# Three of four up-projection blocks of the second feed-forward moved between the last scores of an attention layer

### What does this kernel compute?

```python
x = x + 0.5 * _L0_ffn_ref(_layernorm(x, axis=-1), W1, b1, W2, b2, scale)
x = x + _L0_attn_ref(_layernorm(x, axis=-1), w_attn, b_attn, w_proj, b_proj)
x = x + 0.5 * _L0_ffn_ref(_layernorm(x, axis=-1), W1, b1, W2, b2, scale)

def _L0_ffn_ref(x, W1, b1, W2, b2, scale):      # B, S, D, H = 4, 512, 128, 512
    lt = jax.lax.dynamic_slice_in_dim(x, 1, 16, axis=1)
    even, odd = lt[:, ::2, :], lt[:, 1::2, :]
    m1 = (even[:, :4, :, None] * odd[:, :4, None, :]).reshape(Bx, Hx, Dx)
    m2 = (even[:, 4:, :, None] * odd[:, 4:, None, :]).reshape(Bx, Dx, Hx)
    h = jnp.einsum('bsd,hd->bsh', x, W1) + scale * jnp.einsum('bsd,bhd->bsh', x, m1) + b1
    h = jax.nn.gelu(h, approximate=False)
    return jnp.einsum('bsh,oh->bso', h, W2) + scale * jnp.einsum('bsh,boh->bso', h, m2) + b2
```

### What was edited?

In the second feed-forward (f = 1), blocks 0, 1 and 2 of the first up projection are issued behind score chunks 4, 6 and 8 of the attention's last step, into banks 0, 3 and 2; block 3 goes to bank 1 behind the product with V. The other up projections use banks 4, 5, 6 and 3. The first two Gelus come ahead of the evacuation of the last product with V. On TensorE the down projections of sequences 0 and 1 move between the steps of the last sequence's attention projection; on VectorE the first up weights come ahead of the second normalisation, and the residuals and weights are interleaved anew.

```diff
--- before.py
+++ after.py
@@ -328,7 +328,7 @@
 
             if at_end(b, j, what):
 
-                return [(mT_ok, NQ) if (j, what) == (QUADS - 1, "Y") else (s_max, S_CHUNKS * NQ)]
+                return [(gelu_done, HB * B + 1) if (j, what) == (QUADS - 1, "Y") else (s_max, S_CHUNKS * NQ)]
             n = turn(j, what)
             step = b + (j + later(what)) // QUADS
             while True:
@@ -376,6 +376,23 @@
         def split_k(eng, b, steps=range(3)):
             split(eng, b, kf, kp, kr, k_split, 4, steps)
 
+        def t_bank(f, b):
+
+            return PS[:, 6, :] if (f, b) == (1, 1) else t_ps[f]
+
+        def h_bank(g, i):
+
+            last = {B: (0, 3, 2, 1), B + 1: (4, 5, 6, 3), B + 2: (4, 5, 6, 3), B + 3: (4, 5, 6, 3)}
+            return PS[:, last[g][i], :] if g in last else h_ps[:, i, :]
+
+        def h_before(g, i):
+
+            if g == B:
+                return 0
+            if g == B + 1:
+                return HB * B + 2 if i == HB - 1 else 0
+            return HB * (g - 1) + i + 1
+
         def tiles(t, b):
             return t[:, bass.ds(b * NT, NT), :]
 
@@ -658,14 +675,14 @@
 
             def x_for_ffn(f, b):
                 g = B * f + b
-                x_transposed(ln(2 * f, b), t_ps[f], xT[:, g % 2, :], h_done, HB * (g - 1))
-
-            def gelu(g):
+                x_transposed(ln(2 * f, b), t_bank(f, b), xT[:, g % 2, :], h_done, HB * (g - 1))
+
+            def gelu(g, parts=range(HB)):
 
                 need(act, ffn2_done, g - 1)
-                for i in range(HB):
+                for i in parts:
                     act.wait_ge(h_done, HB * g + i + 1)
-                    act.activation(hT[:, g % 2, i, :], h_ps[:, i, :], ACT.Gelu, bias=b_cols[:, i:i + 1]
+                    act.activation(hT[:, g % 2, i, :], h_bank(g, i), ACT.Gelu, bias=b_cols[:, i:i + 1]
                                    ).then_inc(gelu_done, 1)
 
             def qk(b):
@@ -743,13 +760,14 @@
             x_for_ffn(1, 0)
             attention(B, [1])
             x_for_ffn(1, 1)
+            gelu(B, (0, 1))
             y_out(B - 1, 3)
-            gelu(B)
+            gelu(B, (2, 3))
             gelu(B + 1)
+            x_for_ffn(1, 2)
             proj_rows(B - 1)
-            x_for_ffn(1, 2)
+            gelu(B + 2)
             x_for_ffn(1, 3)
-            gelu(B + 2)
             gelu(B + 3)
 
 
@@ -781,21 +799,32 @@
                 if (kind, b) == (2, 0):
 
                     pe.wait_ge(s_max, S_CHUNKS * NQ)
-                bank = tq_ps[b] if kind == 1 else t_ps[kind // 2]
+                if (kind, b) == (2, 1):
+
+                    pe.wait_ge(exp_done, E_CHUNKS * (NQ - 1) + 8)
+                if (kind, b) == (2, 2):
+
+                    pe.wait_ge(gelu_done, HB * B + 3)
+                bank = tq_ps[b] if kind == 1 else t_bank(kind // 2, b)
                 for i in range(NT):
                     last = pe.transpose(bank[:, i * P:(i + 1) * P], xn[:, b, i, :], ident[:, :])
                 last.then_inc(t_done, 1)
 
-            def up(f, b):
+            def up(f, b, parts=range(HB)):
                 g = B * f + b
                 pe.wait_ge(xT_ok, ln(2 * f, b) + 1)
                 if f == 1 and b == 0:
 
+                    pe.wait_ge(mT_ok, NQ)
+                if f == 1 and b == 1:
+
                     pe.wait_ge(exp_done, E_CHUNKS * NQ)
-                for i in range(HB):
-                    need(pe, gelu_done, HB * (g - 1) + i + 1)
+                for i in parts:
+                    need(pe, gelu_done, h_before(g, i))
+                    if g == B and i == HB - 1:
+                        pe.wait_ge(y_norm, PAIRS - 1)
                     pe.wait_ge(w1_ok, HB * g + i + 1)
-                    pe.matmul(h_ps[:, i, :], w1e[:, g % 2, i * P:(i + 1) * P], xT[:, g % 2, :]).then_inc(h_done, 1)
+                    pe.matmul(h_bank(g, i), w1e[:, g % 2, i * P:(i + 1) * P], xT[:, g % 2, :]).then_inc(h_done, 1)
 
             def down(f, b, parts=range(HB)):
 
@@ -952,13 +981,15 @@
             PARTS = {"V": pv, "M": max_transposes, "Y": y_transposes,
                      "YT": proj_transposes, "PROJ": proj}
 
-            def attention(b, steps=range(QUADS)):
+            def attention(b, steps=range(QUADS), between={}):
                 for j in steps:
                     for what in STEPS[j]:
                         at, part = back(b, j, later(what)), what.rstrip("0123456789")
                         if part == "S":
                             if at or back(b, j, 2):
                                 scores(at, back(b, j, 2), int(what[1:]))
+                            if (j, what) in between:
+                                between[j, what]()
                             continue
                         if at is None:
                             continue
@@ -1014,23 +1045,25 @@
 
             attention(B, [0])
             transposes(2, 0)
-            attention(B, [1])
+            attention(B, [1], {(1, "S4"): lambda: up(1, 0, (0,)), (1, "S6"): lambda: up(1, 0, (1,)),
+                               (1, "S8"): lambda: up(1, 0, (2,))})
             pv(B - 1, 3, 0)
             pv(B - 1, 3, 1)
             pv(B - 1, 3, 2)
             transposes(2, 1)
             pv(B - 1, 3, 3)
             pv(B - 1, 3, 4)
-            up(1, 0)
+            up(1, 0, (3,))
+            up(1, 1)
             y_transposes(B - 1, 3)
-            up(1, 1)
+            transposes(2, 2)
+            down(1, 0)
             proj_transposes(B - 1)
-            transposes(2, 2)
+            down(1, 1, (0, 1))
             proj(B - 1)
-            down(1, 0)
-            down(1, 1)
+            down(1, 1, (2, 3))
+            up(1, 2)
             transposes(2, 3)
-            up(1, 2)
             down(1, 2)
             up(1, 3)
             down(1, 3)
@@ -1233,20 +1266,24 @@
             ln_statistics(2, 1, x2_sb)
             normalised(2, 0, x2_sb)
             ln_statistics(2, 2, x2_sb)
+            up_weights(1, 0)
             normalised(2, 1, x2_sb)
+            normalise(B - 1, 1)
             normalised(2, 2, x2_sb)
-            normalise(B - 1, 1)
-            weights(1, 0)
-            weights(1, 1)
+            up_weights(1, 1)
+            down_weights(1, 0)
+            down_weights(1, 1)
             normalise(B - 1, 3)
+            residual(1, 0, x2_sb, x_sb)
+            weights(1, 2)
             proj(B - 1)
             dve.wait_ge(x2_ok, B)
             ln_statistics(2, B - 1, x2_sb)
+            residual(1, 1, x2_sb, x_sb)
             normalised(2, B - 1, x2_sb)
-            for b in range(B):
-                residual(1, b, x2_sb, x_sb)
-                if b + 2 < B:
-                    weights(1, b + 2)
+            weights(1, B - 1)
+            residual(1, 2, x2_sb, x_sb)
+            residual(1, B - 1, x2_sb, x_sb)
 
 
 _INS = ['L0_attn_x', 'L0_attn_w_attn', 'L0_attn_b_attn', 'L0_attn_w_proj', 'L0_attn_b_proj', 'L0_ffn_W1', 'L0_ffn_b1',
```

### Where does the old version spend its time?

The page is one execution under the profiler, slowest core; times in us unless marked ns, Lnnn a source line. Parts: engine busy times, 40 slices in busy tenths (PEclk is TensorE's granted clock), DMA queues, the critical chain, the costliest instruction groups (busy, mean ns, idle before and its releaser), DMA issues.

```text
span 232.8 us, 5961 instructions
## 1 busy us (share of the span) xinstructions
PE 203.7 (87%) x1734; PEld 106.4 (46%) x1734; DVE 194.2 (83%) x776; ACT 143.3 (62%) x255; POOL 106.0 (46%) x211
## 2 busy tenths in 40 slices
PE   0597999988956998998899999999998999999993
PEld 0457668465412332433343433434334344479663
DVE  4889969708799989999999999999999998837611
ACT  2262463624136877887769778688887796840540
POOL 3534314102948758777644355246442686403000
PEclk9999999999975579999999999999999999999999
DMA  6653200754344502551211122022200023202411
GB/s 186 165 180 94 93 0 0 244 161 139 131 143 150 185 13 69 178 189 53 71 54 44 43 69 70 2 69 68 70 2 2 1 91 109 79 3 47 137 45 45
DMA packets 21055, 20.33 MB, mean 87 GB/s; under 512 B 2086, under 2 KB 19884, under 8 KB 21036
## 3 DMA queue, kind: packets, MB, share of 16 engines
q1 hardware_dynamic: 20208, 19.57, 26.8%
q10 hardware_dynamic: 828, 0.53, 0.8%
HBM read 12.52 MB, written 7.37 MB: 85 GB/s over the span
## 4 chain that ended last, share of the span: by engine, by line
PE 57%; DVE 20%; issue 8%; DMA 5%; POOL 4%; SPq 2%; ACT 2%; DVEq 0%; POOLq 0%; ACTq 0%
PE PS L924 13%; PE PS L866 11%; DVE PS L1159 10%; PE PS L820 10%; PE PS L798 7%; PE PS L890 6%; DVE nmax L1159 4%; DMA x_sb<-in_L_attn_x 2%; PE PS L949 2%; PE PS L786 2%; PE PS L908 2%; DVE xn L1067 1%; DMA k_rows<-kp 1%; PE PS L845 1%; SPq L416 1%
## 5 line engine op out<-in xcount | busy, mean ns | idle before, releaser
L1159 DVE CUSTOM_DVE_ANT_0 PS<-PS,causal 128x512 f32<-128x512 f32 (+3 forms) x256 | 116.0, 529 | 9.6 <-PE PS L866 9.4
L709 ACT ACTIVATE PT<-PS 128x512 f32<-128x512 f32 x160 | 86.5, 597 | 19.3 <-PE PS L890 18.0
L866 PE MATMUL PS<-kb,qb 48*128 48x512 bf16 (+3 forms) x256 | 56.0, 323 | 6.8 <-DVE nmax L1159 3.9
L594 POOL TENSOR_SCALAR_AFFINE_SELECT PT<-PT 128x512 f32<-128x512 f32 x64 | 39.5, 639 | 44.3 <-ACT PT L709 44.0
L890 PE MATMUL PS<-qb,kb 51*128 51x128 bf16 (+3 forms) x256 | 54.5, 315 | 1.4 <-DMA qb<-nmaxT 1.1
L924 PE MATMUL PS<-PT,v_st 128*32 128x256 f32 (+2 forms) x640 | 51.2, 397 | 2.1 <-ACT yT_raw L723 1.7
L866 PEld LDWEIGHTS PS<-kb,qb 48*128 48x128 bf16 x256 | 18.8, 97 | 44.2 <-DVE nmax L1159 28.1
L1159 DVE DVE_READ_ACCUMULATOR2_ANT nmax<- 128x1 f32 x256 | 36.3, 142 | 0.0
L507 POOL TENSOR_TENSOR rstd<-var_eps,mhalf 128x4 f32<-128x4 f32 x12 | 12.4, 1035 | 46.8 <-DVE var_eps L1057 46.7
L820 PEld LDWEIGHTS PS<-w2e,hT 128*128 128x128 f32 x256 | 30.0, 192 | 2.0 <-issue 1.8
L820 PE MATMUL PS<-w2e,hT 128*128 128x128 f32 x256 | 30.6, 275 | 0.0
(11 more groups left out here) (92 smaller groups left out, 194.7 us busy)
## 6 DMA issues: line engine op xcount, KB each, us to landing
even_bc<-even_rows SPq DMA_DIRECT2D x8, 512.0 KB, 3.6
qb<-q_rows SPq DMA_DIRECT2D x32, 96.0 KB, 2.3
kb<-k_rows SPq DMA_DIRECT2D x32, 96.0 KB, 2.4
q_rows<-qp SPq DMA_DIRECT2D x4, 384.0 KB, 2.6
k_rows<-kp SPq DMA_DIRECT2D x4, 384.0 KB, 3.0
x_sb<-in_L_attn_x SPq DMA_DIRECT2D x4, 256.0 KB, 5.7
q_rows<-qp SPq DMA_DIRECT2D x4, 256.0 KB, 2.9
k_rows<-kp SPq DMA_DIRECT2D x4, 256.0 KB, 3.1
```

Of the source, the lines that this page charges most:

```text
L594: pool.affine_select(out=part, in_=part, compare_op=ALU.is_ge, fill=0.0, base=0, pattern=[[0, 4], [1, P]], channel_multiplier=-1).then_inc ...
L709: act.activation(PT[:, j % 2, c * 512:(c + 1) * 512], e_bank(j, c), ACT.Exp).then_inc(exp_done, 1)
L866: return pe.matmul(dst, rows_of(qb, hh, j, ROWS)[:, i * P:w], rows_of(kb, hh, j, ROWS)[:, 0:w])
L1159: return dve.tensor_tensor_reduce(out=src, in0=src, in1=causal[:, T - src.shape[1]:T], scale=-1.0, scalar=-NEG, op0=ALU.add, op1=ALU.min, ...
```

### How long did it take before?

| what | value |
|---|---|
| time, median of 3 runs | 233.79 us (233.51 to 234.94) |
| the profiled execution's own time | 234.53 us |
| span of its trace | 232.8 us |
| TensorE (PE) busy | 203.7 us, 87% |
| VectorE (DVE) busy | 194.2 us, 83% |
| ScalarE (ACT) busy | 143.3 us, 62% |
| GpSimd (POOL) busy | 106.0 us, 46% |
| 190.0 to 196.0 us: PE, DVE, ACT busy | 6.00, 5.51, 5.04 us |
| 201.0 to 206.4 us: PE, DVE, ACT busy | 5.02, 2.04, 4.78 us |
| 214.5 to 229.2 us: PE, DVE, ACT busy | 14.67, 5.54, 6.10 us |

### What happened to the run time?

Change in run time: +2.6%.

The changed kernel took 240.85 us (median of 238.68 to 243.02) against 233.69 us before: a ratio of 1.026, with a 95% interval of 1.018 to 1.034. By the medians of all executions it is slower by 7.2 us, by the ratio by 6.1 us; that it is slower is clear, that it is slower by more than 2% is not. The time lies outside the range of the prediction. The other three took 238.68, 239.80 and 241.90 us with mean granted TensorE clocks of 0.964, 0.964 and 0.954. The one of 241.90 us is the profiled one; its span is 240.2 us against 232.8 before.

The account below looks back on a forecast made before the run. TensorE was taken to bound the stretch from the last group's scores to the last down projection, so only its idle time counts: 1.2 + 0.8 + 0.2 - 0.3 - 0.3 = +1.6 us, 235.4 us, range 233.3 to 236.8.

Parts of the forecast that it names:

- both stops that it priced: TensorE's waits for w1e: 1.2 us ahead of up block 0, and 0.8 plus 0.2 us ahead of the last up projection.
- The first up block would wait 1.2 us for its weights: Up block 0 behind score chunk 4, near 191.9, needs w1e, whose even rows land near 192.8; TensorE stands still 1.2 us.
- Up blocks hide 0.3 us in waits for ScalarE: Inside the last exponentials some matmul time really waits for ScalarE; up blocks of 0.86 us each hide 0.3 us.
- The last up projection would wait 1.0 us: Before the last up projection: 10.1 us chain against 9.3 us of TensorE work, 0.8 us, plus 0.2 for VectorE's third weights.
- Won 0.3 us: Between the second up projection's end and the attention projection's release, a down projection fills 0.3 us of TensorE idle time.
- The rival that the prediction named: Matmul ends hide real exponential waits, three blocks (2.6 us) run for nothing, even_bc in time: 231.7 us; no separate chance given.

### Why was the prediction wrong?

The prediction was 235.4 us, 1.6 us slower, with 236.8 as the end of its range; measured were 240.85 us, 7.2 us slower by the medians and 6.1 us by the ratio of 1.026. The side was right, and both stops that it priced are there. The step that failed is its view of the three up blocks between the last exponentials: it counted them as a gain of 0.3 us, and it put at nothing the cover that they gave at their old place and the clock behind a stop. In the trace the two stops that were priced are 3.5 us of the loss, and what was priced at nothing or as a gain is 3.9 us.

The main cause of the measured outcome is the place of these three up blocks: with the blocks put back in one piece behind the last product with V and all else of the new order kept, the kernel took 235.64 us beside 234.8 for the kernel before, a ratio of 1.004 in place of 1.026. That is 5.2 of the 6.1 us. What remains is the last up projection's wait for its weights, less what the new order wins: with that wait removed as well (weights formed from W1 alone, so that nothing waits for the even rows) the kernel took 233.73 us beside 234.2, a ratio of 0.997.

Point by point:

- **The first up block would wait 1.2 us for its weights: right mechanism, too small.** The trace shows a stop of 1.71 us. The even rows were issued at 189.54 and landed 3.81 us later, where the estimate (near 192.8 for an issue at 189.24) allowed 3.6, and the first block could start only at 193.98.
- **The clock behind a stop: not in the prediction.** In the profiled execution the granted clock went from 1.00 to 0.50 (1.2 GHz) behind that stop, and the stretch from the first up block to the last product with V took 7.70 us. With the first sequence's weights formed without the even rows, and so no stop, it took 6.12 us, and with the stop filled by two spare up blocks 5.93 us, both at a clock of 1.00. So about 1.6 us there. In the trace of another run, which kept this stop (1.76 us) and lost only the last wait, the clock stood at 0.50 for almost 7 us and the stretch took 9.21 us. The Trainium skill, page "TensorE: Matmul & The Clock Gate", section "HAM oscillation — how this bites in real kernels", describes TensorE falling back to the lower clock over waits for transfers, in its example of some 3 to 5 us, with the work behind the wait starting at the lower clock. The fall is the same here, but behind stops of only 1.7 and 1.8 us. It is not the price of every execution: two of the changed kernel ran at a mean clock of 0.964, as the kernel before does (0.963), and were still 5.0 and 6.1 us slower than it, and filling the stop did not lower the median. So the clock is not what makes most of the loss.
- **"Up blocks hide 0.3 us in waits for ScalarE": failed, and with the wrong sign.** The three blocks hid nothing that the runs show. Without the stop each cost 1.06 us alone against 0.86 in a row (3.45 us for four), and they broke up the pairs of score chunks for the exponentials: six chunks took 1.92 us in place of 1.40. That is 0.6 + 0.5 = 1.1 us lost.
- **The cover for the second up projection's weights: not in the prediction.** The whole first up projection (3.6 us) used to run while the second sequence's input was evacuated and its weights formed. With one block left there, TensorE stood still for 1.03 us, and that block, alone again, cost about 0.2 us more than in a row. A part of the stop is one slow instruction: the first of the four w1e operations took 1.31 us where their median is 0.346, while GpSimd added the output bias to x2 (3.73 us from 202.98). The Trainium skill, page "SBUF — State Buffer", section "Who interferes with whom", states that a VectorE instruction with two SBUF inputs contends with a GpSimd instruction that reads SBUF; the trace agrees, 1.31 against 0.346 us. The kernel before had it too (1.35 us), but behind the cover.
- **The last up projection would wait 1.0 us: right mechanism, too small.** The prediction weighed a chain of 10.1 us, from the projection over the round trip through DRAM to the weights, against 9.3 us of TensorE work and added 0.2 for VectorE. The trace shows a stop of 1.82 us. TensorE's side fits: from the end of the projection at 218.08 to the stop at 227.48 it is 9.4 us. The chain took 11.1, to 229.16: from the issue of the even rows to the first weights it was 4.9 us (4.76 of them to land), not the 4.3 of before (4.2 to land), and VectorE was 0.4 us late at the residual sum because it was still forming the third sequence's weights. Taken away by itself, with the blocks back at their old place, this wait was worth 1.6 us.
- **"Won 0.3 us" by putting a down projection under the evacuation: consistent with the runs.** TensorE was idle for 0.39 us ahead of the attention projection in the trace before, and not at all in the trace after. With the blocks back and the last wait gone, the ratio was 0.997 (0.995 to 0.999), 0.7 us below the kernel before; how that divides among the parts of the new order was not measured.

The spans add up. The trace after is 7.4 us longer: it comes 0.3 us later to this stretch (189.54 against 189.24 at the issue of the even rows), then stop 1.7, clock 1.6, blocks and chunks alone 1.1, the fourth block alone 0.2, stop 1.0, stop 1.8, less 0.3 to 0.5 won, 7.2 to 7.4 us. Without the clock it is 5.8 us, near the 5.0 and 6.1 of the two executions at 0.964. What stays open is how often the clock falls, and so its share of the median.

The rival that the prediction named, by which the blocks would run for nothing between the exponentials and give 231.7 us, fell twice: TensorE was not waiting there, and the even rows were not in time.

### What carries over to other kernels?

Work that is moved ahead in an engine's order takes its inputs' arrival with it: look up when the last of them lands, before asking whether there is a gap, and count what a stop does to TensorE's clock behind it. On an engine that the chain of waits hardly leaves there is little for moved work to win, here nothing, and it loses what it covered at its old place, here the forming of the next weights, and what splitting a row of matmuls costs. When a wait is delayed on one chain, follow also the other chains that it pushes against the end, here the last sequence's round trip through DRAM.

### What did the runs show of the hardware?

- Behind a stop of 1.71 us in fully busy work TensorE's granted clock fell to 0.50 in the changed kernel's trace, for about 3 us of the busy work behind it, and behind the same stop of 1.76 us in another trace for almost 7 us. With the stop filled by spare matmuls it stayed at 1.00. A stop of 1.82 us ahead of the last up projection, in the changed kernel's trace, was followed by a clock of 1.00 up to TensorE's last matmul.
- A 128 x 512 float32 matmul block took 0.86 us in a row of its kind and 1.06 us between matmuls of other kinds at a clock of 1.00, as the chain of waits counts it.
- The same 512 KB transfer of the even rows to all partitions took 3.8 us to land at 189.54. Later, with stores of finished outputs issued right behind it, it took 4.2 us at 213.04 in the kernel before, 4.33 at 217.70 with the blocks back and 4.76 at 223.92 in the changed kernel; why the last took longest is not shown.
